# Gate groups merged, W_dec on 128 partitions and work moved between engines in a fused MoE and gated-FFN kernel

### What does this kernel compute?

```python
# layer 0, conditioning: a low-rank matrix of its own for each sequence
U = (mu @ W_dec + b_dec).reshape(B, IN_DIM + 1, K)          # K = 30, mu: 128 x 64
param = einsum('bik,kj->bij', U, V)
out = einsum('bsd,bde->bse', x, param[:, :-1]) + param[:, -1][:, None]
# layer 0, feed-forward: 8 experts (hidden 256), the best 2 weighted by softmax
gate = xf @ Wg.T + bg; topk_scores, topk_idx = top_k(gate, 2); w = softmax(topk_scores)
h = gelu(einsum('td,ehd->teh', xf, W1) + b1); o = einsum('teh,eoh->teo', h, W2) + b2
# layer 1, conditioning: table-driven layer norms, three small MLPs, a mix
cat = concat([w[0]*h, w[1]*t, w[2]*m, w[3]*n, w[4]*r, w[5]*s])
y = _ln(silu(cat @ int_W1 + int_b1) @ int_W2 + int_b2)
# layer 1, feed-forward (width 512), with ternary weights
h = silu(x@w1 * w1_s) * (x@w2 * w2_s); h = gelu(h@h1 * h1_s); h = gelu(h@h2 * h2_s); x + h@w3 * w3_s
```

### Which lines change?

- W_dec is loaded with half of its columns on partitions 0 to 63 and half on 64 to 127; the bias b_dec is no longer a row of the product but is added where U leaves PSUM. The loads of later blocks' x move from ScalarE's queue to SyncE's.
- A dummy Gelu is executed early on ScalarE.
- The gates of blocks 1 to 7 go in two groups (1 to 3, 4 to 7) in place of three, and a group's gates are stored in one transfer per copy, in a layout (block, tile, expert, token).
- The check of the low parts moves from VectorE to ScalarE (Abs with a sum), and one of GpSimd's two copies of each split (L1413) to ScalarE.
- The warm-up has 3.5 matmuls in place of 5, and ORDER is new for all engines.

```diff
-    GROUPS = ((0, 1), (1, 2), (2, 5), (5, 8))
+    GROUPS = ((0, 1), (1, 4), (4, 8))
-        GWD = nc.dram_tensor("gate_w", [NB, E, T], F32, kind="Internal").ap()
+        GWD = nc.dram_tensor("gate_w", [NB, TT, E, P], F32, kind="Internal").ap()
-        WARM = 5
+        WARM = (T, T, T, T // 2)
...
 "PE":
-                (1, "H0 H1 -O6 H2 H3 -O7 H4 H5 H6 -XT H7 tm7 H8 B H9 gm5 O0 gx2 O1 H10 O2 O3 O4 H11 H12 gm6 H13 -Tt H14 H15 gm7 O5"),
-                (2, "H0 H1 -O6 H2 =Ts H3 H4 -O7 H5 gx3 =Th H6 H7 =Z B O0 =Y H8 H9 -XT O1 H10 H11 O2 H12 O3 low H13 =YT H14 O4 H15 "
-                    "-Tt br"),
+                (1, "H0 -O5 -O6 H1 H2 -O7 H3 gm4 gm5 H4 -XT H5 H6 B H7 O0 H8 O1 H9 O2 H10 H11 O3 H12 -Tt H13 gm6 H14 H15 gm7 O4"),
+                (2, "H0 H1 -O5 H2 -O6 =Ts H3 H4 -O7 H5 H6 =Th gx2 H7 -XT B =Z O0 H8 =Y H9 H10 low O1 H11 O2 H12 H13 br"),
+                (2, "=YT O3 -Tt H14 =F0 H15"),
...
 "DVE":
-                (1, "q0 -x q1 sml0 gww2 -st0 wl3 q2 sml1 q3 sml2 tb7 wl0 q4 -hg -t q5 -s gxl2 q6 q7 top3 -hc -oh gww3"),
-                (2, "q0 gxl3 q1 q2 lc0 -x lc1 =a q3 lc2 =st2 -st0 lc3 lc4 lc5 q4 q5 -t la =flo -hg =u0 q6 -s =u1 q7 -oh -hc =u2 x "
-                    "=fl0"),
+                (1, "q0 tb6 -st0 q1 q2 tb7 q3 -t wl3 -hg q4 q5 q6 -s q7 top2 -hc gww2 x -oh gxl2 st0"),
+                (2, "q0 q1 =a lm q2 =st2 -oh la q3 -t -hg =flo q4 -s =u0 q5 -hc =u1 q6 q7 =u2 x =fl0 =fl1 =u3 =fl2 =fl3 st0"),
...
 "SP":
-                (1, "gb0 sts3 +lt sgp1 sts4 gb1 lr -li sts5 gb2 gb3 sts6 vts vtl sgw2 sgp2"),
-                (2, "gb0 gb1 lr +lt gb2 gb3"),
-                (3, "gb0 lr =li sgw3 +lt sts7 gb1 sgp3 gb2 +lr -li gb3"),
+                (1, "gb0 sgp1 +lt gb1 lr sts4 vts sts5 +lr gb2 gb3 vtl"),
+                (2, "gb0 +lt gb1 =li sts6 sts7 -li sgp2 gb2 sgw2 gb3"),
+                (3, "gb0 lr -li gb1 +lr gb2 gb3 +lt ~stored"),
...
-            load(Wd[0:MU // 2, :], A["W_dec"][0:MU // 2, :], ld_wd)
+            load(Wd[0:MU, :], A["W_dec"][:, KR * DH:KR * (D + 1)], ld_wd)
+            load(keep[0][:, :], A["xT"][:, 0:T], x_in[0])
             load(W1T[:, :], A["W1T"], ld_W1T)
-            load(keep[0][:, :], A["xT"][:, 0:T], x_in[0])
...
+            def tcg(b):
+                dst = tsS[b % 2] if b else ts[0]
+                act.activation(dst[64:96, :], tT[b % 2][:, :], ACT.Copy).then_inc(tc_hi2, 1)
...
+            def low_check(n):
+                w, half = ((w12, None), (h1w, 0), (h1w, 1), (h2w, 0), (h2w, 1), (w3, None))[n]
...
+                act.activation(flat(hB[1])[:, at:at + v.shape[1]], v, ACT.Abs, accum_out=lowm[:, n:n + 1]).then_inc(low_part, 1)
...
+            def gel():
+                act.activation(warmA[:, 64:P], onesf[:, 64:P], ACT.Gelu)
...
-            load(Wd[MU // 2:MU, :], A["W_dec"][MU // 2:MU, :], ld_wd)
-            load(muT[0:MU, :], A["cond_512T"], ld_wd)
-            load(Wd[MU:MU + 1, :], A["b_dec"], ld_wd)
+            load(Wd[MU:P, 0:KR * DH], A["W_dec"][:, 0:KR * DH], ld_wd)
+            for at in (0, MU):
+                load(muT[at:at + MU, :], A["cond_512T"], ld_wd)
...
-                    dve.tensor_copy(Wp[0:MU + 1, mine, :], wd[:, mine, :]).then_inc(wd_dve, 1)
+                    dve.tensor_copy(turned_wd[1][:, mine, :], wd[1][:, mine, :])
+                    dve.tensor_copy(turned_wd[0][:, mine, :], wd[0][:, mine, 0:DH]).then_inc(wd_dve, 1)
...
-                step(pool.tensor_tensor(dst[32:64, :], tT[b % 2][:, :], dst[0:32, :].bitcast(F32), ALU.subtract))
-                pool.tensor_copy(dst[64:96, :], dst[0:32, :].bitcast(F32)).then_inc(tc_lo, 1)
+                pool.tensor_tensor(dst[32:64, :], tT[b % 2][:, :], dst[0:32, :].bitcast(F32), ALU.subtract).then_inc(tc_lo, 1)
```

More of the change, by code:

```diff
@@ L109, in build @@
         ixcm = sb("ixcm", [P, NJ], I32)
-        gwbs = sb("gwbs", [P, 4, T])
-        gwb = [gwbs[:, 2 * i:2 * i + 2, :] for i in range(2)]
+        gwbs = sb("gwbs", [P, 2, 2 * T])
+        gwb = [gwbs[:, i, :].rearrange("p (j w) -> p j w", j=TT) for i in range(2)]
         ts = [sb(f"ts{i}", [KA, T], F32R) for i in range(2)]
@@ L118, in build @@
         early = ExitStack()
-        Wd = sb("Wd", [P, KR * (D + 1)], stack=early)
+        DH = D // 2
+        Wd = sb("Wd", [P, KR * (DH + 1)], stack=early)
         W1T = sb("W1T", [P, E * H], stack=early)
-        gap = sb("gap", [P, 6656 - KR * (D + 1) - E * H], stack=early)
+        gap = sb("gap", [P, 6656 - KR * (DH + 1) - E * H], stack=early)
         VT3 = gap[:, 0:KA]
+        bdec = gap[:, KA:KA + KR]
+        bdec_u = gap[0:KR, KA + KR:KA + KR + 1]
         earlyP = sb("earlyP", [P, 10 * P + 3 * NI + E + 3], stack=early)
@@ L160, in build @@
         h1s, h2s = parts(hs, 2048, 2048)
-        Wp = hs[:, 0:KR * (D + 1)].rearrange("m (k i) -> m k i", k=KR)
+        Wp = hs[:, 0:KR * D].rearrange("m (k i) -> m k i", k=KR)
+        wd = [Wd[0:MU, :].rearrange("m (i k) -> m k i", k=KR), Wd[MU:P, 0:KR * DH].rearrange("m (i k) -> m k i", k=KR)]
+        wd_u = Wd[0:MU, KR * DH:KR * (DH + 1)]
+        turned_wd = [Wp[0:MU, :, DH:D], Wp[MU:P, :, 0:DH]]
         warmA = sb("warmA", [2, P], stack=early)
@@ L209, in build @@
         TSD = nc.dram_tensor("t_split", [NB, KA, T], F32, kind="Internal").ap()
-        GWD = nc.dram_tensor("gate_w", [NB, E, T], F32, kind="Internal").ap()
-        GWS = nc.dram_tensor("gate_parts", [2, NB, E, T], F32, kind="Internal").ap()
+        GWD = nc.dram_tensor("gate_w", [NB, TT, E, P], F32, kind="Internal").ap()
+        GWS = nc.dram_tensor("gate_parts", [2, NB, TT, E, P], F32, kind="Internal").ap()
         VD = nc.dram_tensor("vec_parts", [2, P, P], F32, kind="Internal").ap()
@@ L214, in build @@
         CT = nc.dram_tensor("ctm", [A["ctg"].shape[0] * A["msg"].shape[0], 3 * P], F32, kind="Internal").ap()
-        ld_v, ld_wd, ld_small, ld_W1T, ld_const, ld_state = sems("ld_v", "ld_wd", "ld_small", "ld_W1T", "ld_const", "ld_state")
+        ld_v, ld_wd, ld_bd, ld_small, ld_W1T, ld_const, ld_state = sems("ld_v", "ld_wd", "ld_bd", "ld_small", "ld_W1T", "ld_const", "ld_state")
         ld_x = sems("ld_x0", "ld_x1")
@@ L224, in build @@
         a_mm, a_hi, a_lo, ix_ready, pchain = sems("a_mm", "a_hi", "a_lo", "ix_ready", "pchain")
-        tc_mm, tc_ready, tc_hi, tc_lo, gate_mm = sems("tc_mm", "tc_ready", "tc_hi", "tc_lo", "gate_mm")
+        tc_mm, tc_ready, tc_hi, tc_hi2, tc_lo, gate_mm = sems("tc_mm", "tc_ready", "tc_hi", "tc_hi2", "tc_lo", "gate_mm")
         ts_stored = sems("ts_stored0", "ts_stored1")
@@ L232, in build @@
             "w_hi", "w_lo", "small_src", "small_hi", "small_lo", "terms_out", "terms_in", "b2_hi", "b2_lo")
-        low_max, low_row, low_flag = sems("low_max", "low_row", "low_flag")
+        low_part, low_max, low_row, low_flag = sems("low_part", "low_max", "low_row", "low_flag")
         aw_max, aw_exp, aw_ready, s_mm, sz_ready, s_th, sa_ready, sy_mm, sv_ready, srs_ready, sy_ready, syT_mm, syT_ready, wsc_ready, fold_mm = sems(
@@ L293, in weights_done @@
         def weights_done(eng, *ns):
-            eng.wait_ge(w_lo, max((4, 1, 2, 3)[n] for n in ns))
+            eng.wait_ge(w_lo, max((3, 1, 2, 4)[n] for n in ns))
         def wide(v, n):
@@ L320, in build @@
             "ACT": (
[18 rows of a table removed]
[19 rows of a table added]
             ),
             "DVE": (
[16 rows of a table removed]
[15 rows of a table added]
             ),
             "POOL": (
-                (0, "tcl0 tcl1 tcl2 tcl3 srt ix tab tcl4 tcl5 rt0 tcl6 tcl7 rt1"),
-                (1, "tab -rt2 rt0 rt1"),
+                (0, "tcl0 tcl1 tcl2 srt ix tcl3 tab tcl4 tcl5 rt0 tcl6 tcl7 rt1"),
+                (1, "tab rt0 -rt2 rt1"),
                 (2, "tab rt0 -rt2 rt1"),
[L362 to L365, removed]
+                (3, "tab -rt2 rt0"),
+                (4, "tab -rt1 rt0 -rt2"),
+                (5, "tab -rt1"),
+                (6, "tab =rt2 -rt0 -rt1"),
                 (7, "tab -rt0 -rt1 =rt2 -rt2 rt0 rt1 rt2"),
@@ L368, in build @@
             "SP": (
-                (0, "sts1 sgw0 sgp0 gb0 lr sts2 gb1 +lt gb2 gb3 sgw1"),
-                (1, "gb0 sts3 +lt sgp1 sts4 gb1 lr -li sts5 gb2 gb3 sts6 vts vtl sgw2 sgp2"),
-                (2, "gb0 gb1 lr +lt gb2 gb3"),
-                (3, "gb0 lr =li sgw3 +lt sts7 gb1 sgp3 gb2 +lr -li gb3"),
-                (4, "gb0 ^stored gb1 -lx gb2 +lt +lr gb3 -li"),
-                (5, "gb0 ^stored -lx gb1 gb2 +lt gb3 -li ~stored"),
-                (6, "gb0 -lx +lt lr -li gb1 li gb2 gb3 ~stored +lr"),
-                (7, "gb0 gb1 -lx gb2 li ~stored lx gb3 =stored -sor sop"),
[5 rows of a table added]
+                (5, "gb0 ^stored -li gb1 -lx gb2 +lr gb3 +lt"),
+                (6, "gb0 ^stored -li gb1 -lx gb2 gb3 +lt li ~stored"),
+                (7, "gb0 -lx gb1 lr gb2 li gb3 ~stored lx =stored -sor sop"),
             ),
@@ L427, in store_gw @@
                 sp.wait_ge(gwT_ready, g + 1)
-                for n, b in enumerate(range(*GROUPS[g])):
```

(119 more changed lines are left out.)

### Where does the old version spend its time?

The page is one execution under the profiler, slowest core; times in us unless marked ns, Lnnn a source line. Parts: engine busy times, 40 slices in busy tenths (PEclk is TensorE's granted clock), DMA queues, the critical chain, the costliest instruction groups (busy, mean ns, idle before and its releaser), DMA issues.

```text
span 452.7 us, 5734 instructions
## 1 busy us (share of the span) xinstructions
PE 421.4 (93%) x1807; PEld 273.5 (60%) x1807; DVE 322.2 (71%) x671; ACT 278.9 (62%) x485; POOL 147.4 (33%) x136
## 2 busy tenths in 40 slices
PE   5897998959999999999999999999899997999994
PEld 2855554524565675577657765766467655687773
DVE  3789789967997857784676868947586588747633
ACT  1457745570784676588555776785277646857553
POOL 3037874960264087240163100475221011110000
PEclk9897999997999999999999999999899999999999
DMA  8964634353244135402161031144310020000001
GB/s 244 375 274 135 191 108 134 94 180 123 80 147 128 48 104 164 173 1 96 66 201 56 2 110 53 51 145 138 140 46 3 25 70 1 1 0 25 0 0 49
DMA packets 16717, 45.04 MB, mean 99 GB/s; under 512 B 3209, under 2 KB 4910, under 8 KB 16110
## 3 DMA queue, kind: packets, MB, share of 16 engines
q1 hardware_dynamic: 12064, 31.28, 20.9%
q0 software_dynamic: 3584, 10.49, 7.4%
q10 hardware_dynamic: 1039, 2.89, 2.0%
HBM read 40.64 MB, written 4.03 MB: 99 GB/s over the span
## 4 chain that ended last, share of the span: by engine, by line
PE 70%; POOL 8%; DVE 8%; issue 6%; ACT 5%; DMA 2%; ACTq 0%; POOLq 0%; DVEq 0%
PE bank L735 20%; PE bank L633 16%; PE bank L681 7%; PE bank L771 5%; PE bank L720 4%; PE bank L625 4%; POOL tsS L1412 3%; DMA Wd<-b_dec_in 2%; PE bank L812 2%; PE bank L688 2%; PE bank L760 2%; PE bank L649 1%; POOL gp L1399 1%; PE bank L541 1%; ACT mG L874 1%
## 5 line engine op out<-in xcount | busy, mean ns | idle before, releaser
L633 PE MATMUL bank<-mG,W 128*128 128x512 f32 x256 | 121.2, 601 | 0.4 <-DVE mG L1152 0.3
L874 ACT ACTIVATE mG<-bank,keepP 128x512 f32<-128x512 f32 x128 | 85.0, 685 | 34.9 <-PE bank L625 30.0
L1419 POOL TENSOR_TENSOR rstd<-ve,mhalf 128x4 f32<-128x4 f32 x24 | 33.5, 1397 | 175.2 <-DVE ve L1168 175.0
L1152 DVE TENSOR_TENSOR mG<-mG,gwbs 128x1024 f32<-128x1024 f32 x64 | 77.8, 1227 | 11.1 <-ACT mG L874 7.3
L633 PEld LDWEIGHTS bank<-mG,W 128*128 128x128 f32 x256 | 48.0, 192 | 41.3 <-issue 37.1
L625 PE MATMUL bank<-ts,A 96*128 96x512 f32 x128 | 64.0, 531 | 5.9 <-ACT mG L874 5.7
L1399 POOL DMA_INDIRECT gp<-pgb_in,ixall x32 | 41.2, 1286 | 36.5 <-DVE norms L1205 25.1
L939 ACT ACTIVATE G<-bank,keepP 128x512 f32<-128x512 f32 x48 | 33.0, 693 | 29.8 <-PE bank L735 28.9
L735 PE MATMUL bank<-hA_h,h1w_h 128*128 128x512 f32 x96 | 39.9, 415 | 0.0
L735 PE MATMUL bank<-hB_h,h2w_h 128*128 128x512 f32 x96 | 39.1, 407 | 0.0
L625 PEld LDWEIGHTS bank<-ts,A 96*128 96x128 f32 x128 | 24.2, 195 | 22.7 <-ACT mG L874 11.3
(11 more groups left out here) (236 smaller groups left out, 805.8 us busy)
## 6 DMA issues: line engine op xcount, KB each, us to landing
gwbs<-gate_w SPq DMA_DIRECT2D x32, 512.0 KB
outT<-keep SPq DMA_DIRECT2D x8, 256.0 KB, 2.1
keep<-xT_in SPq DMA_DIRECT2D x6, 256.0 KB, 2.9
t_split<-tsS SPq DMA_DIRECT2D x7, 192.0 KB, 2.4
ts<-t_split SPq DMA_DIRECT2D x7, 192.0 KB, 4.0
W1T<-W1T_in SPq DMA_DIRECT2D x1, 1024.0 KB, 9.9
W<-W2T_in SPq DMA_DIRECT2D x1, 1024.0 KB, 14.9
hs<-h1T_in SPq DMA_DIRECT2D x1, 1024.0 KB, 6.8
```

Source lines behind the costliest of these rows:

```text
L633: mm = pe.matmul(OACC[:, :], W2[:, e * HC + c, :], mG[n % NMG][:, c, :], start=False, stop=(e == E - 1 and c == HC - 1))
L874: act.activation(mG[e % NMG][:, c % HC, :], HM[n % 2][:, :], ACT.Gelu, bias=b1c[:, c:c + 1]).then_inc(m_gelu, 1)
L1152: dve.tensor_tensor(mG[n % NMG][:, :, :], mG[n % NMG][:, :, :], gwb[(n // 2) % 2][:, n % 2, :].unsqueeze(1).broadcast_to([P, HC, T]), ALU. ...
L1419: step(pool.tensor_tensor(rstd[:, n, :], ve[:, n, :], mhalf[:, :], ALU.pow))
```

### What were the times without the change?

| | before |
|---|---|
| median of 3 runs (lowest to highest), us | 455.04 (454.62 to 456.5) |
| the profiled execution, us | 454.78, span 452.7 |
| PE busy, us | 421.4 (93%) |
| DVE busy, us | 322.2 (71%) |
| ACT busy, us | 278.9 (62%) |
| POOL busy, us | 147.4 (33%) |
| mean granted clock of TensorE | 0.977 |
| PE waiting at L812 for the turned W_dec (DVE, L1358) | 3.6 us, once |
| ACT, one 128x512 Gelu (L874), mean | 685 ns |
| shares of the chain that ended last: PE, POOL, DVE | 70%, 8%, 8% |

### What was predicted before the run?

The prediction took TensorE to bound the kernel (PE busy 421.4 of 452.7 us). Its terms summed as 455.0 - 6 - 2 - 1.5 + 1.5 = 447.0, shaded to 446.5 us, range 439.5 to 452.

### Faster or slower?

The kernel now needs 2.6% less time.

The changed kernel took 443.06 us (median of 4 runs, 442.14 to 445.36) where the kernel before took 455.77 us beside it (4 runs, 454.62 to 457.04): 12.7 us less, ratio 0.974 with a 95% interval of 0.9706 to 0.9774. The profiled execution of the changed kernel took 443.04 us.

What follows compares the result with a forecast made beforehand.

Steps and rivals of the forecast that it cites:

- VectorE's relief: Whole kernel: the forecast was shaded from 447.0 to 446.5 us for the work taken off VectorE.
- The wait in front of Z: Start of block 2: one group for blocks 1 to 3 removes 3.6 us idle and about 2 at half clock; 6 us.
- The stretch from 36 to 44 us: Early Gelu table, one less top-2 round and lighter GpSimd give back about half of 4.4 us lost; 2 us.
- new waits of the new order: No place named: 1.5 us added to the time for waits that the new order brings.
- W_dec on 128 partitions lands earlier: W_dec's landing at 10.9 us, 3.6 us of PE wait behind it: 128 partitions and fewer transfers ahead give 1.5 us.
- The check of the low parts adds 7.5 us to ScalarE: Block 2: ScalarE gets about 7.5 us of check and some 3 us of copies; 62% busy, so most hides.
- The way to a slower kernel: VectorE, blocked at group 4 to 7's low part before block 2's first gate product, delays O0 and Z: 459 us; slower 0.05.

### Why was the prediction right on the total, and where its steps missed?

The prediction was 446.5 us with a range of 439.5 to 452; the measured 443.06 us lies in it, and the direction was right. By place it forecast 6 us at the start of block 2, about 2 us net ahead of it, nothing behind it, and 0.5 us for VectorE's relief. The traces, 11.5 us apart, have 7.3 us in block 2, 2.4 ahead of it and 1.8 behind it. What it had wrong is what these gains hang on.

Every trace can be cut at the first hidden chunk (H0) of blocks 2 and 3:

| kernel (one trace each), us | H0 of block 2 at | block 2 | from H0 of block 3 to the end |
|---|---|---|---|
| before | 89.5 | 34.5 | 328.7 |
| changed | 87.1 | 27.2 | 326.9 |
| before, with the two gate groups alone | 99.3 | 27.3 | 329.0 |
| before, with the early Gelu alone | 91.1 | 33.0 | 333.0 |
| before, with VectorE's low part of the last gates ahead of block 2's first product | 89.6 | 32.2 | 333.0 |
| before, with the groups, the early Gelu and one load of block 7 moved up | 99.9 | 27.3 | 326.3 |
| changed, the check of the low parts back on VectorE | 87.0 | 36.3 | 325.2 |
| changed, the check back on VectorE and PE's turn for it late | 87.5 | 36.5 | 327.5 |
| changed, the second copy of each split back on GpSimd | 89.2 | 28.0 | 326.7 |
| changed, without the early Gelu | 90.5 | 27.2 | 326.9 |
| changed, with all three of these put back | 90.7 | 36.6 | 325.2 |

**Main cause: the gates of blocks 1 to 3 in one group, in an order that does not pay for it elsewhere.** Before, VectorE stood 3.61 us for block 2's gates and PE 3.64 us behind it, with some 7 us of low clock after that. With the groups merged, block 2 takes 27.3 us instead of 34.5 even in the old order and with the check still on VectorE. But alone this made the kernel slower (458.37 us, ratio 1.0108), as block 2 then started 9.8 us later. The new order brings that start back to 90.7 us without the moved work and to 87.1 with it. What share of this is the order's and what the new loads' and stores', no run separates.

**The check must be off VectorE in this order.** With the check put back on VectorE alone, block 2 takes 36.3 us, PE stands 5.63 us at the check's last matmul, and the kernel takes 450.86 us: 7.8 of the 12.7 us gained are lost. VectorE then has 28.7 us of work in this block, where PE has 26.3 in the changed kernel; without the check VectorE has 22.4. This is the price of the check in the new order, which wants the check's result 17.9 us into the block; in the old order with the groups merged it came at 23 us, with VectorE busy for 26.3 of 27.3 us, and cost PE no wait. Moving PE's turn late did not help (453.21 us), but that run also moved the flag that the branch needs behind some 4.6 us of other work on VectorE.

**Neither of two parts by itself gives any of the gain.** The new order with the check, GpSimd's copies and the Gelu table all put back took 459.19 us, ratio 1.0107. The groups, the early table and one load moved up, on the old order, took 457.48 us, ratio 1.0043. The check and the copies moved on the old order were not run.

Point by point:

- *The wait in front of Z goes with the new groups, 6 us.* Right for the block: the wait went, and block 2 became 7.3 us shorter, 7.2 by the groups alone. What is missing is the cost: "block 2's gates are stored a block earlier, and this wait goes" was taken as a gain by itself, and the groups alone lost more ahead of block 2 than they gave. The two measures for block 2, 7 us by the groups and 9 us by the check, are not to be added: each is of the same block in its own order.
- *The stretch from 36 to 44 us gives back half, 2 us*, and *new waits of the new order, 1.5 us*. These two belong together. Block 0 went from 28.8 to 21.5 us, with no low clock left, but block 1 grew from 24.5 to 28.2, with PE waiting 2.4 us at the gate scores, the longer time for GpSimd's low parts, and a low stretch of 6.8 us behind. Both blocks together gave 3.6 us where the two terms say 0.5: the low stretch moved rather than went, and the idle time fell by 2.1 us. The early table alone did nothing on the old order (455.89 us, ratio 1.0014). Taken out of the new one it cost 2.3 us by the medians (445.39 us, which its interval does not tell from the changed kernel) and 3.4 us at the start of block 2. The table load itself is 1.28 us, and the first Gelu follows it within 0.02 us in the kernel before (37.23 plus 1.28, then 38.52). The Trainium skill, "ScalarE: Activation LUTs", section "What ACT_TABLE_LOAD costs", gives 1283 ns for the load, which the trace shows, and a drain of some 1380 ns with it, which the trace does not show here.
- *W_dec on 128 partitions lands earlier, 1.5 us.* Wrong: the last load for U landed at 11.08 us, against 10.89, with the DMA engines full from 5 to 12 us (busy share 1.05), and the first hidden chunk began at 37.4 instead of 36.2 us. Over six traces with the new loads and five with the old (each kernel with its variants), the first product of U began at 11.4 us on the mean (10.4 to 12.1) against 11.8, so at best 0.4 us is in the layout. The clock at the start of U went the other way: the low stretch there is about 7 us long in four of the six new traces and 3.4 in two, and 3.4 us or nothing in the five old ones. The six also have the shorter warm-up (5.29 us of PE's time instead of 6.65), which the prediction did not count; no run varied it by itself.
- *The check of the low parts adds 7.5 us to ScalarE and most of it hides.* It did: the check takes 7.1 us there, the copies 4.9 where the prediction had 3, and PE's waits for ScalarE's Gelus of the hidden chunks still fell from 5.7 to 1.1 us over the span. What failed is the other side, VectorE's "relief", set at 0.5 us: in the new order 7.8 us hang on it.
- Nothing was forecast behind block 2. Blocks 3 to 6 take 186.4 to 186.8 us in the six traces of the new order and 188.3 to 188.5 in the five of the old one: some 1.7 us, in part three matmuls that now run later.
- The way to a slower kernel, VectorE blocked at the last low part ahead of block 2's first product, did not come: the low part was done at 96.7 us and the product started at 98.33.

So the total is partly luck: the terms for the layout and for the block 0 stretch were off, and the forecast by place came out near because the new order avoids the loss that the groups bring alone, of which the prediction says nothing.

What stays open: whether an order made for the check on VectorE could do as well, and how the copies and the table share the rest. Each of these two is worth 2 to 3 us by the medians, no more than their intervals, and 2.1 and 3.4 us at the start of block 2; put back together they moved it by 3.6, no more than the table alone.

### What carries over to other kernels?

When every engine runs a fixed list, a removed wait can be worth nothing until the steps that feed it move too: here the gain of 7.2 us in block 2 cost 9.8 us ahead of it until the order was new. So measure a piece both ways, put into the old order and taken out of the finished one, and read either result as one for that order only. Cut the traces at one point that all kernels pass with the same work done, and look at how far that point moves between kernels that do not differ ahead of it: here 0.5 us, while a single block ahead of it moved by 2. Compare, block by block, the busy time of each engine with the length that the block should have: an engine at 72% over the whole span had 28.7 us of work for a block of 27.2. And a branch on a computed flag is a wait of every step behind it: what computes the flag must be done, by the list of its engine, when the branch's turn comes.
